# Layer 3's bias of a two-of-eight expert MLP: by matmul, or made by ScalarE and added by GpSimd

**Profiler page.** The page is one execution under the profiler, slowest core; times in us unless marked ns, Lnnn a source line. Parts: engine busy times, 40 slices in busy tenths (PEclk is TensorE's granted clock), DMA queues, the critical chain, the costliest instruction groups (busy, mean ns, idle before and its releaser), DMA issues.

```text
span 100.8 us, 1418 instructions
## 1 busy us (share of the span) xinstructions
PE 96.3 (96%) x440; PEld 78.9 (78%) x440; DVE 74.9 (74%) x140; ACT 63.9 (63%) x110; POOL 64.9 (64%) x98
## 2 busy tenths in 40 slices
PE   5999999999999999999999999999999999999970
PEld 4588867888878888888888888888888888888850
DVE  1467699999968595968686868687677878679970
ACT  1549879597869595947767583929383847631420
POOL 6079999998999999999999999999400000000000
PEclk9999999999999999999999999999999999999999
DMA  2989990000000079997000000000000000000005
GB/s 85 308 271 415 421 379 34 0 0 10 3 0 0 13 281 395 348 416 265 8 0 0 0 0 0 0 0 0 0 0 7 0 0 0 0 0 3 0 0 208
DMA packets 3879, 9.75 MB, mean 97 GB/s; under 512 B 456, under 2 KB 1672, under 8 KB 3872
## 3 DMA queue, kind: packets, MB, share of 16 engines
q1 hardware_dynamic: 3296, 9.18, 24.4%
q10 hardware_dynamic: 576, 0.49, 1.5%
HBM read 9.11 MB, written 0.56 MB: 96 GB/s over the span
## 4 chain that ended last, share of the span: by engine, by line
PE 81%; POOL 6%; DMA 4%; DVE 3%; issue 1%; ACTq 1%; DVEq 0%; POOLq 0%
PE bank L634 27%; PE bank L636 27%; PE bank L635 27%; DMA par_sb<-in_params 4%; POOL w_lo L268 2%; POOL sq L274 2%; POOL w_hi L264 1%; DVE h_lo L489 1%; DVE ssq L556 1%; DVE bank L484 1%; PE bank L780 1%; DVE h_lo L478 1%; ACTq L374 0%; PE bank L764 0%; DVE sq L628 0%
## 5 line engine op out<-in xcount | busy, mean ns | idle before, releaser
L634 PE MATMUL bank<-h_hi,w_hi 128*128 128x512 f32 (+1 forms) x100 | 38.4, 384 | 0.2 <-DVE h_lo L489 0.2
L636 PE MATMUL bank<-h_hi,w_lo 128*128 128x512 f32 (+1 forms) x100 | 38.1, 381 | 0.0
L635 PE MATMUL bank<-h_lo,w_hi 128*128 128x512 f32 (+1 forms) x100 | 38.1, 381 | 0.0
L478 DVE TENSOR_TENSOR h_lo<-bank,h_hi 128x512 fp32r<-128x512 f32 x32 | 21.8, 687 | 9.2 <-ACT bank L391 9.2
L268 POOL TENSOR_TENSOR w_lo<-w_raw,w_hi 128x256 fp32r<-128x256 f32 (+1 forms) x23 | 21.4, 931 | 1.9
L634 PEld LDWEIGHTS bank<-h_hi,w_hi 128*128 128x128 f32 x100 | 18.8, 188 | 4.5 <-DVE h_lo L489 0.8
L389 ACT ACTIVATE h_hi<-bank,par_sb 128x512 fp32r<-128x512 f32 x32 | 22.2, 692 | 0.1
L407 ACT ACTIVATE h_hi<-bank 128x512 fp32r<-128x512 f32 x18 | 10.8, 599 | 17.7 <-DVE bank L498 17.7
L636 PEld LDWEIGHTS bank<-h_hi,w_lo 128*128 128x128 f32 x100 | 18.8, 188 | 3.7
L635 PEld LDWEIGHTS bank<-h_lo,w_hi 128*128 128x128 f32 x100 | 18.8, 188 | 3.5
L391 ACT ACTIVATE bank<-bank,par_sb 128x512 f32<-128x512 f32 x32 | 21.4, 669 | 0.0
(11 more groups left out here) (84 smaller groups left out, 81.4 us busy)
## 6 DMA issues: line engine op xcount, KB each, us to landing
cw_all<-cw_by_expert SPq DMA_DIRECT2D x8, 512.0 KB, 7.2
w_raw<-in_weights SPq DMA_DIRECT2D x7, 512.0 KB, 8.1
x_sb<-in_x SPq DMA_DIRECT2D x3, 128.0 KB, 2.8
w_raw<-in_weights SPq DMA_DIRECT2D x1, 256.0 KB, 3.9
out<-sq SPq DMA_DIRECT2D x1, 256.0 KB, 2.0
w_raw<-in_weights ACTq DMA_DIRECT2D x1, 128.0 KB, 2.6
x_sb<-in_x ACTq DMA_DIRECT2D x1, 128.0 KB, 3.0
w_raw<-in_weights SPq DMA_DIRECT2D x1, 128.0 KB, 4.9
```

Source lines behind the costliest of these rows:

```text
L478: nc.vector.tensor_tensor(h1_lo[:, u % 2, m, :], z1[u % 2][m][:, :], h1_hi[:, u % 2, m, :].bitcast(F32), ALU.subtract).then_inc(lo1_done, 1)
L634: nc.tensor.matmul(ps, a_hi, v_hi, start=start, stop=False)
L635: nc.tensor.matmul(ps, a_hi, v_lo, start=False, stop=False)
L636: return nc.tensor.matmul(ps, a_lo, v_hi, start=False, stop=stop)
```

**Timings so far.**

| | before |
|---|---|
| median of 3 runs | 102.77 us (102.64 to 105.89) |
| the profiled execution's own time | 102.58 us |
| its span | 100.8 us |
| PE, busy | 96.3 us (96%) |
| DVE, busy | 74.9 us (74%) |
| ACT, busy | 63.9 us (63%) |
| POOL, busy | 64.9 us (64%) |
| PE's share of the chain that ended last | 81% |
| granted TensorE clock | 1.0 |

**Computes.**

```python
var = jnp.mean(x * x, axis=-1, keepdims=True)
xn = rms_w * (x * jax.lax.rsqrt(var + EPS))
gate = xn @ wg_W + wg_b + (genre_embed @ gg_W + gg_b)
gate_w = jax.nn.softmax(gate, axis=-1)
topk_w, topk_i = jax.lax.top_k(gate_w, TOP_K)
cw = jnp.sum(jax.nn.one_hot(topk_i, E, dtype=x.dtype) * topk_w[..., None], axis=-2)
h1 = jax.nn.relu(jnp.einsum('bsh,ehm->bsem', x, W1) + b1)
h2 = jax.nn.relu(jnp.einsum('bsem,emn->bsen', h1, W2) + b2)
out_e = jnp.einsum('bsen,enh->bseh', h2, W3) + b3
return x + jnp.einsum('bseh,bse->bsh', out_e, cw)
```

**Patch.** The two bias matmuls go, with the parts that GpSimd made for them (`bias_parts`) and their three loads. Instead b3 is loaded with features on partitions, and bias times weight is made for 16 tiles of 128x512 (expert and chunk): four by GpSimd itself, twelve by ScalarE, two behind layer 2 of each unit from 9 to 14, in four buffers. GpSimd adds all sixteen to `y_early`; VectorE waits for the last before its own add to it. Beside that GpSimd squares x earlier, VectorE and GpSimd take some steps of the gate in another order, and the last half of y is transposed and copied in two tiles, one by ScalarE and one by VectorE.

```diff
@@ sync
+            first = cols["b3"][0]
+            sp.dma_start(b3_cols[:, :], params[0:E, first:first + H].rearrange("e h -> h e"),
+                         allow_slow_non_contiguous=True).then_inc(b3_in, 16)
...
-            for i in range(3):
-                sp.dma_start(cw_rows[i * Q:i * Q + E, :], cw_by_expert.rearrange("(e t) p -> e (t p)", e=E)) \
-                    .then_inc(cw_rows_in, 16)
@@ gpsimd
+            square(0)
             pool.wait_ge(par_in, 16)
...
+            square(1)
...
-            square(0)
             split(0, 1)
             split(1, 0)
-            square(1)
-            split(0, 2)
...
+            split(0, 2)
             split(1, 1)
             split(1, 2)
+            ranks()
             split(2, 0)
-            ranks()
...
-            bias_parts()
+            def add_bias(i, product):
+                c = i % NCH
+                if i < NCH:
+                    pool.wait_ge(y_early_sum, EARLY - NCH + c + 1)
+                else:
+                    pool.wait_ge(bias_added, i - 1)
+                nc.gpsimd.tensor_tensor(y_early[:, c, :], y_early[:, c, :], product, ALU.add).then_inc(bias_added, 1)
+
+            pool.wait_ge(b3_in, 16)
+            for i in range(OWN):
+                e, c = i // NCH, i % NCH
...
+                nc.gpsimd.tensor_scalar(y_early[:, NCH + c, :], cw_all[:, e, c, :], b3_cols[:, e:e + 1], None, ALU.mult) \
+                    .then_inc(own_bias, 1)
+                pool.wait_ge(own_bias, i + 1)
+                add_bias(i, y_early[:, NCH + c, :])
+            for i in range(OWN, NCH * E):
+                pool.wait_ge(bias_made, i - OWN + 1)
+                add_bias(i, bias3[:, i % 4, :])
@@ scalar
+            def bias(i):
+                e, c = i // NCH, i % NCH
+                if c == 0:
+                    act.wait_ge(cw_in[e], 16)
+                if i >= OWN + 4:
+                    act.wait_ge(bias_added, i - 3)
+                nc.scalar.activation(bias3[:, i % 4, :], cw_all[:, e, c, :], ACT.Copy, scale=b3_cols[:, e:e + 1]) \
+                    .then_inc(bias_made, 1)
...
             for u in range(EARLY + 2, U - 1):
                 layer2(u)
+                if u >= E + 1:
+                    for c in range(NCH):
+                        bias(OWN + NCH * (u - E - 1) + c)
                 if u + 2 < U:
                     layer1(u + 2)
@@ vector
             sum_squares(0)
             layer1(0, 0)
+            sum_squares(1)
             layer1(0, 1)
-            layer1(1, 0)
-            sum_squares(1)
...
+            layer1(1, 0)
...
-            dve.wait_ge(y_early_sum, EARLY)
+            dve.wait_ge(bias_added, NCH * E)
             dve.wait_ge(l3_done, U - NCH)
             nc.vector.tensor_tensor(y_early[:, 1, :], y_early[:, 1, :], acc[1][:, :], ALU.add).then_inc(acc1_read, 1)
             gated(U - 1, 0)
@@ tensor
-                if u == U - 3:
-                    pe.wait_ge(b3_done, 2)
-                    pe.wait_ge(cw_lo_done, 1)
-                    for c in range(NCH):
-                        nc.tensor.matmul(acc[c][:, :], b3_parts[:, :], cw_parts[:, c * C:(c + 1) * C],
-                                         start=False, stop=False)
@@ pieces of the end
-        PIECES = [(0, 0, TC), (1, 0, TC // 2), (1, TC // 2, TC // 2)]
+        PIECES = [(0, 0, TC), (1, 0, TC // 2), (1, TC // 2, 1), (1, TC // 2 + 1, 1)]
```

More of the change, by code:

```diff
@@ L31, in build_moe_residual @@
     EPS = 1e-6
-    Q = 32
     WARM = 5
     EARLY = 6
+    OWN = 4
     assert H == P and NCH == 2 and K == 2 and P % B == 0 and S == TT * (P // B)
@@ L85, in build_moe_residual @@
         cw_by_expert = nc.dram_tensor("cw_by_expert", [E * TT, P], F32, kind="Internal").ap()
-        b3_parts = sb("b3_parts", [2 * Q + E, H], F32R)
-        cw_rows = sb("cw_rows", [2 * Q + E, T])
-        cw_parts = sb("cw_parts", [2 * Q + E, T], F32R)
+        b3_cols = sb("b3_cols", [P, E])
+        bias3 = sb("bias3", [P, 4, C])
         y_early = sb("y_early", [P, EARLY, C])
@@ L98, in columns @@
             return par_sb[0:rows, first:first + n]
-        wg_sb, rms_sb, gg_sb, cond_sb, b3_sb = (columns(n) for n in ("wg", "rms", "gg", "cond", "b3"))
+        wg_sb, rms_sb, gg_sb, cond_sb = (columns(n) for n in ("wg", "rms", "gg", "cond"))
         b1_sb, b2_sb = (columns(n).rearrange("p (u k) -> p u k", k=K) for n in ("b1", "b2"))
@@ L160, in build_moe_residual @@
         cw_in = [sem(f"cw_in{e}") for e in range(E)]
[L161 to L165, removed]
         w_hi_first = sem("w_hi_first")
@@ L182, in build_moe_residual @@
         x_whole = sem("x_whole")
+        b3_in = sem("b3_in")
+        own_bias = sem("own_bias")
+        bias_made = sem("bias_made")
+        bias_added = sem("bias_added")
         acc1_read = sem("acc1_read")
@@ L185, in build_moe_residual @@
         yT_done = sem("yT_done")
-        o_done = [sem(f"o_done{i}") for i in range(3)]
+        o_done = [sem(f"o_done{i}") for i in range(4)]
         stored = sem("stored")
@@ L191, in build_moe_residual @@
         X_FIRST = 2
-        PIECES = [(0, 0, TC), (1, 0, TC // 2), (1, TC // 2, TC // 2)]
+        PIECES = [(0, 0, TC), (1, 0, TC // 2), (1, TC // 2, 1), (1, TC // 2 + 1, 1)]
         def y_ps(i):
-            return (z2[1], acc[1], z1[0][0])[i]
+            return (z2[1], acc[1], z1[0][0], z2[0])[i]
         def l3_ps(i):
-            return (acc[0], z1[1][0], z1[1][1])[i]
+            return (acc[0][:, :], z1[1][0][:, 0:C // 2], z1[1][1][:, 0:P], z1[1][1][:, P:2 * P])[i]
         def last_half(h):
@@ L229, in _ @@
                     .then_inc(cw_in[e], 16)
-            for i in range(3):
-                sp.dma_start(cw_rows[i * Q:i * Q + E, :], cw_by_expert.rearrange("(e t) p -> e (t p)", e=E)) \
-                    .then_inc(cw_rows_in, 16)
-            for i, (c, t, n) in enumerate(PIECES[:-1]):
+            for i, (c, t, n) in enumerate(PIECES[:2]):
                 cut = slice(c * TC + t, c * TC + t + n)
@@ L236, in _ @@
                 sp.dma_start(out_d[:, cut, :], o_sb[:, cut, :]).then_inc(stored, 16)
-            sp.wait_ge(stored, 16 * len(PIECES))
+            sp.wait_ge(stored, 48)
         @block.gpsimd
@@ L247, in _, with square @@
                 nc.gpsimd.memset(code[:, :, e], (E - e) / (2 * E)).then_inc(consts_set, 1)
-            nc.gpsimd.memset(cw_parts[:, :].bitcast(F32), 0.0).then_inc(parts_cleared, 1)
+            def square(c):
+                for i in (2 * c, 2 * c + 1):
+                    pool.wait_ge(x_in[i], 16)
+                nc.gpsimd.tensor_tensor(sq[:, ts(c), :], x_sb[:, ts(c), :], x_sb[:, ts(c), :], ALU.mult) \
+                    .then_inc(sq_done, 1)
+            square(0)
             pool.wait_ge(par_in, 16)
@@ L367, in _ @@
                     .then_inc(y_early_sum, 1)
-            bias_parts()
+            def add_bias(i, product):
[8 more added lines that the diff above has]
+                e, c = i // NCH, i % NCH
+                pool.wait_ge(cw_in[e], 16)
+                pool.wait_ge(y_early_sum, EARLY - NCH + c + 1)
+                if i >= NCH:
+                    pool.wait_ge(bias_added, i - 1)
+                nc.gpsimd.tensor_scalar(y_early[:, NCH + c, :], cw_all[:, e, c, :], b3_cols[:, e:e + 1], None, ALU.mult) \
[5 more added lines that the diff above has]
+                add_bias(i, bias3[:, i % 4, :])
         @block.scalar
@@ L430, in _ @@
                 layer1(u + 2)
+            def bias(i):
[6 more added lines that the diff above has]
+                    .then_inc(bias_made, 1)
+            act.wait_ge(b3_in, 16)
             for u in range(EARLY + 2, U - 1):
                 layer2(u)
+                if u >= E + 1:
+                    for c in range(NCH):
+                        bias(OWN + NCH * (u - E - 1) + c)
                 if u + 2 < U:
@@ L443, in _ @@
                 nc.scalar.activation(h2_hi[:, u % 2, 1, cut], last_half(h), ACT.Relu).then_inc(hi2_done, 1)
[L445 to L452, removed]
+            for i in (0, 2):
+                c, t, n = PIECES[i]
+                cut = slice(c * TC + t, c * TC + t + n)
+                act.wait_ge(yT_done, i + 1)
+                nc.scalar.activation(o_sb[:, cut, :], y_ps(i)[:, 0:n * H].rearrange("p (t h) -> p t h", t=n),
+                                     ACT.Copy).then_inc(o_done[i], 1)
+            c, t, n = PIECES[3]
+            cut = slice(c * TC + t - 1, c * TC + t + n)
+            act.wait_ge(o_done[2], 1)
+            act.wait_ge(o_done[3], 1)
             act.dma_start(out_d[:, cut, :], o_sb[:, cut, :]).then_inc(stored, 16)
@@ L620, in _ @@
             for i, (c, t, n) in enumerate(PIECES):
-                dve.wait_ge(l3_done, U - 1 + i)
+                dve.wait_ge(l3_done, U - 1 + min(i, 2))
                 cut = slice(t * P, (t + n) * P)
-                nc.vector.tensor_tensor(y_sb[:, c, cut], l3_ps(i)[:, 0:n * P], y_early[:, c, cut], ALU.add) \
+                nc.vector.tensor_tensor(y_sb[:, c, cut], l3_ps(i), y_early[:, c, cut], ALU.add) \
```

(5 more changed lines are left out.)

**Estimate beforehand.** TensorE, busy 96.3 of 100.8 us, was taken to bound the kernel. The end moves by 5.9 us, less 0.2 us for VectorE and 0.4 us at start and tail, about 5.2 us: 107.9 us, range 105.0 to 109.4 us.

**After the run.** Slower: a run takes 10.3% more time than it did.

The changed kernel takes 113.8 us (median of 6 runs, 112.4 to 114.6) against 102.7 us before: 1.103 times as long, 95% interval 1.099 to 1.107.

The account below looks back on a forecast made before the run.

Parts of the forecast that it names:

- The ring: ScalarE and VectorE, units 9 to 13: 6.3 us per unit with two products, 0.8 us too long, adding 4.0 us.
- The last products come behind unit 14's second relu: That relu at 93.9 us, first product at 95.0 us, GpSimd's two adds end at 97.6 us; VectorE's add waits for them.
- the sum: At the end: 5.9 us later, less 0.2 us for VectorE without gaps and 0.4 us elsewhere, about 5.2 us.
- The end moves by as much as the last matmuls' start: Last matmuls start 3.2 us after VectorE's add, formerly at 91.72 us; the end moves by 5.9 us.
- 0.4 us gained at the start and in the tail: Squares first can save 0.2 us of TensorE idling at 15 us, the last half in tiles perhaps 0.2 us.
- The other side: Products fit ScalarE's idle time without delaying the loop, GpSimd's last adds cost only part of 2.6 us: 103.8 us.

**Why the prediction was right in its direction and too small.**

The main cause: the twelve products of bias and weight were put where ScalarE has no time to spare, between a unit's gated relu and layer 1, and VectorE's next gating waits behind them. With a buffer for each of the twelve products instead of four buffers in all, the kernel took 1.071 times the time before; with the products also moved behind layer 1, into ScalarE's idle time, 1.016 times. That second step is 5.6 us of the 10.6 us lost. The wait for a buffer, which the first step removed, is another 3.3 us. VectorE's wait for GpSimd's last two adds, with what stands behind it, is 2.8 us: with every product made by unit 13, and two of GpSimd's own four products given to ScalarE, the ratio fell to 0.989. The intervals of the ratios leave each of these three differences uncertain by about 1 us. They add up to 11.7 us, the 10.6 us lost and the 1.1 us by which the last kernel is faster than the one before.

Point by point:

- *The ring, in which ScalarE and VectorE wait for each other once per unit: 5.2 us, 6.3 us with two products, 0.8 us too long, 4.0 us in all.* The mechanism held and the size nearly: 6.25 us per unit instead of 5.44 us, 4.3 us over units 9 to 14 in the profile. That the ring came so close is in part luck: two products took 1.24 us of it (70.62 to the next piece of layer 1 at 71.86 us) and not 1.1 us, and the two gatings 1.41 us and not 1.52 us. The reading that carried it is worth keeping: ScalarE's idle time of 1.55 us ahead of the relu looks like room for 1.3 us of products, but the relu waits there for VectorE, which had waited for ScalarE's layer 1. What is put ahead of layer 1 comes out again behind that idle time; put behind layer 1, the same products fill it (0.30 us of it were left).
- *The last products come behind unit 14's second relu and GpSimd's two adds follow, so that VectorE's add starts 3.7 us after that relu.* It was 3.9 us (98.4 to 102.28 us), where it had been 1.3 us before, and VectorE stood 2.46 us of it for GpSimd.
- *What the sum left out: the wait for a buffer.* This is the step that failed. The sum put it at nothing without a reason: it treated the products as free to be written whenever ScalarE came to them, and never priced GpSimd's own four products. They took 1.57 us each, with their adds 11.7 us (66.48 to 78.14 us), so that the first of ScalarE's buffers came free after 79 us while ScalarE stood before it from 76.98 us on: 3.0 us of waiting, 3.2 us of the profile's difference. With a buffer for each product this wait was gone, and 3.3 us of the time with it.
- *The end moves by as much as the last matmuls' start.* That missed too. TensorE idled 2.82 us ahead of them, until VectorE, late by its wait for GpSimd's last adds, had gated unit 15. Then they ran at 1.2 GHz, the lower of its two clocks, and took 1.24 us longer than before (2.72 against 1.48 us). With a buffer for each product alone TensorE idled 3.54 us and they took 2.73 us; with the products also behind layer 1 it idled 2.06 us and they took 1.54 us, at the full clock. So in these profiles this cost goes with the 5.6 us above. But the products' place alone doesn't settle it: with them behind layer 1 and only four buffers, after the same 2.06 us of idle time, the clock fell halfway through (0.74 in the mean over them) and they took 1.99 us. The granted clock is in the windows of the changed kernel (busy us of each engine, the granted clock behind them):

```profile
core 0: us, PE busy (x) PEld busy (x) DVE busy (x) ACT busy (x) POOL busy (x), PEclk, DMA share, GB/s
...
100.00:105.00 5.00, 2.36 (x15) 1.75 (x13) 2.71 (x5) 1.39 (x4) 2.25 (x2) 0.96 0.01 2
105.00:108.00 3.00, 2.82 (x13) 2.82 (x14) 1.81 (x5) 0.00 (x0) 0.00 (x0) 0.50 0.00 0
```

- *0.4 us gained at the start and in the tail.* Not shown: squares first, the gate's new order and the last half in two tiles, with the bias left to its two matmuls, gave 0.998 times the time before (0.993 to 1.003), an interval that holds no gain and a gain of 0.4 us alike. (The sum's own parts, 5.9 less 0.2 and 0.4 us, make 5.3 us and not 5.2 us.)
- *The other side, 103.8 us, if the products fit into ScalarE's idle time.* That is what happened when they were moved there, each with its own buffer: 1.016 times, 104.3 us. Most of the loss was a property of the place, not of the work.

Between the 107.9 us forecast and the 113.3 us measured (1.103 times 102.7 us) lie 5.4 us. The wait for a buffer is 3.3 us of them, the slower last matmuls 1.2 us, the gain that wasn't shown 0.4 us (an estimate, as it mixes ratios with one profile); the rest is smaller than the spread of the executions.

The 1.2 us by which the changed kernel's profile was late already at unit 9 (first gated relu at 62.87 against 61.69 us) stay partly open. There TensorE ran at the lower rate until about 8.5 us, its starts 0.43 us apart where they were 0.23 us apart from about 6 us on before. Of the five edited kernels with the same code at the start, three didn't show it in their profiles and two did, so it doesn't come with the code alone; how often it struck the changed kernel's other executions wasn't measured.

**What to carry to other kernels.**

An engine's idle time is room only if the work goes behind what others wait for: follow the idle time to its releaser, and if that releaser in turn waited for this engine, the loop's length, not the engine's busy share, decides. When work moves to a helper engine, price each of its instructions and ask when the first buffer comes back; a ring of buffers lets a late consumer stop an early producer. And give the helper its last input early enough, and little enough work, that its last result isn't what the end waits for: the same adds, with the last two products made one unit earlier and two of the helper's own four products moved away from it, took the kernel from 1.016 to 0.989 of the time before.

**What the runs showed of the hardware.**

- GpSimd's product of a 128x512 float32 tile with a column of per-partition values took 1.57 us, more than its add of two such tiles (1.29 us) and 2.5 times its split multiply of the same size by constants (0.62 us). The three groups of the changed kernel, by shape (busy us, mean ns of one, idle before):

```profile
L366 POOL TENSOR_SCALAR y_early<-cw_all,b_cols 128x512 f32<-128x512 f32 x4 | 6.3, 1565 | 0.0
...
L357 POOL TENSOR_TENSOR y_early<-y_early 128x512 f32<-128x512 f32 x4 | 5.2, 1290 | 0.3
...
L270 POOL TENSOR_SCALAR w_hi<-w_raw 128x512 fp32r<-128x512 f32 x8 | 5.0, 620 | 0.0
```

- After idling, TensorE took up work at nearly its full rate and fell to about half of it a little later: in the changed kernel, behind a 3.70 us gap, the starts at 86.72, 87.05 and 87.29 us are 0.33 and 0.24 us apart, those at 88.77 and 89.20 us 0.43 us, and at 97 us again 0.23 us. The Trainium skill (TensorE: Matmul & The Clock Gate, section "Wait — 56ns, not 53.3ns?") gives 427 ns between starts of 512 columns at 1.2 GHz and 216 ns at 2.4 GHz. These rows agree on the first with 0.43 us and lie somewhat above the second with 0.23 us.
- VectorE did not slow beside GpSimd's adds: in the kernel before, its h_lo of layer 1 took 691 to 693 ns both at 59.1 and 60.2 us, while GpSimd added, and at 80.8 and 82.0 us, when GpSimd had nothing left to do. The Trainium skill (GPSIMD Engine Reference, section "8. Key points") says that the two share their SBUF interfaces and that VectorE's instructions with two SBUF inputs contend. This one reads one input from PSUM, and the trace shows no contention for it.
